# Attention scores of a decoder layer as fp32r on two row halves, with TensorE's slot in pairs

**Profile.** The page is one execution under the profiler, slowest core; times in us unless marked ns, Lnnn a source line. Parts: engine busy times, 40 slices in busy tenths (PEclk is TensorE's granted clock), DMA queues, the critical chain, the costliest instruction groups (busy, mean ns, idle before and its releaser), DMA issues.

```text
span 994.4 us, 20451 instructions
## 1 busy us (share of the span) xinstructions
PE 866.7 (87%) x5232; PEld 514.6 (52%) x5233; DVE 680.4 (68%) x1656; ACT 600.7 (60%) x1355; POOL 262.4 (26%) x253
## 2 busy tenths in 40 slices
PE   5639999989999998999999999986249999979996
PEld 2202424435444443443543533445248999979995
DVE  5447778777878877878778788724655555546775
ACT  4205676666676576567667567665136666667772
POOL 4600131220250151142134030030520000025775
PEclk9858999999999999999999999995569999999998
DMA  3691132133233133223325325010233444434554
GB/s 123 138 257 36 56 99 72 38 96 72 52 123 78 45 113 90 52 76 109 79 69 145 92 70 200 3 44 27 106 123 123 127 129 129 132 115 132 174 173 129
DMA packets 91707, 100.49 MB, mean 101 GB/s; under 512 B 14822, under 2 KB 85606, under 8 KB 91366
## 3 DMA queue, kind: packets, MB, share of 16 engines
q1 hardware_dynamic: 85478, 82.70, 29.5%
q0 software_dynamic: 6144, 16.79, 5.5%
HBM read 59.26 MB, written 39.85 MB: 100 GB/s over the span
## 4 chain that ended last, share of the span: by engine, by line
PE 54%; DVE 9%; issue 7%; ACT 4%; DMA 3%; POOL 2%; DVEq 1%; ACTq 0%; POOLq 0%; SPq 0%
PE bank L799 16%; PE bank L546 6%; PE bank L614 6%; PE bank L601 6%; PE bank L521 3%; DVE mneg L1282 3%; PE bank L582 2%; PE bank L810 2%; DMA got<-y_rows,result_now 2%; PE bank L531 2%; PE bank L665 2%; PE bank L837 2%; PE bank L635 2%; PE bank L654 1%; PE bank L623 1%
## 5 line engine op out<-in xcount | busy, mean ns | idle before, releaser
L1282 DVE TENSOR_REDUCE mneg<-bank 128x1 f32<-128x512 f32 x512 | 335.8, 683 | 121.7 <-PE bank L546 120.0
L1027 ACT ACTIVATE probs<-bank 128x512 f32<-128x512 f32 x512 | 284.5, 602 | 222.7 <-PE bank L601 221.5
L546 PE MATMUL bank<-KS,QS 96*128 96x512 bf16 x512 | 203.6, 398 | 21.9 <-DVE mneg L1282 14.8
L601 PE MATMUL bank<-QS,KS 98*128 98x512 bf16 x512 | 196.3, 386 | 18.8 <-DMA QS<-mparts 14.8
L614 PE MATMUL bank<-probs,VO 128*32 128x512 f32 x1024 | 137.8, 610 | 6.3 <-ACT o_sb L973 5.8
L601 PEld LDWEIGHTS bank<-QS,KS 98*128 98x128 bf16 x512 | 50.6, 99 | 155.3 <-ACT probs L1027 74.7
L1933 POOL DMA_INDIRECT got<-y_rows,result_now x64 | 74.4, 1163 | 184.8 <-issue 174.2
L546 PEld LDWEIGHTS bank<-KS,QS 96*128 96x128 bf16 x512 | 50.1, 98 | 114.2 <-DVE mneg L1282 87.3
L1876 POOL DMA_INDIRECT x_rows<-xn,rows_i x64 | 66.7, 1042 | 35.7 <-DVE rows_i L1494 19.1
L1866 POOL TENSOR_TENSOR rstd<-var,minus_half 128x4 f32<-128x4 f32 x16 | 16.4, 1023 | 207.6 <-DVE var L1345 207.6
L799 PE MATMUL bank<-w,xT 128*128 x432 | 71.1, 300 | 0.0
(11 more groups left out here) (138 smaller groups left out, 1252.1 us busy)
## 6 DMA issues: line engine op xcount, KB each, us to landing
qk_parts<-parts SPq DMA_DIRECT2D x32, 384.0 KB, 2.5
QS<-qk_parts SPq DMA_DIRECT2D x192, 64.0 KB, 3.0
KS<-qk_parts SPq DMA_DIRECT2D x192, 64.0 KB, 3.1
xt<-x_rows SPq DMA_DIRECT2D x72, 128.0 KB, 2.0
y_rows<-yt SPq DMA_DIRECT2D x72, 128.0 KB, 1.9
xs<-in_x SPq DMA_DIRECT2D x8, 512.0 KB, 7.6
x_turned<-xrT SPq DMA_DIRECT2D x8, 512.0 KB, 3.1
xs<-x_turned SPq DMA_DIRECT2D x16, 256.0 KB, 4.3
```

Of the source, the lines that this page charges most:

```text
L546: pe.matmul(bank[4 + n % 2][:], QS[par][0:KS_ROWS, m, q * P:(q + 1) * P], KS[par][0:KS_ROWS, m, :], start=True, stop=True).then_inc(mx_rea ...
L601: pe.matmul(bank[n % NSB][:], KS[par][0:KM_ROWS, h, kb * P:(kb + 1) * P], QS[par][0:KM_ROWS, h, :], start=True, stop=True).then_inc(s_read ...
L1027: act.activation(probs[:, s % 2, j, :], bank[(GH * s + j) % NSB][:], ACT.Exp, scale=HD ** -0.5).then_inc(exp_done, 1)
L1282: dve.tensor_reduce(mneg[:, g % 2, m % GH * TB + q:m % GH * TB + q + 1], bank[4 + n % 2][:], AX.X, ALU.max, negate=True).then_inc(max_done, 1)
```

**Starting point.**

| | before |
|---|---|
| time, median of 3 | 996.89 us |
| profiled execution, its own time | 996.2 us |
| its span | 994.4 us |
| mean granted TensorE clock | 0.943 |
| TensorE (PE) busy | 866.7 us, 87% |
| VectorE (DVE) busy | 680.4 us, 68% |
| ScalarE (ACT) busy | 600.7 us, 60% |
| GpSimd (POOL) busy | 262.4 us, 26% |

**Computes.**

```python
qkv = jnp.einsum('bsd,ed->bse', x, qkv_w) + qkv_b
...
scores = jnp.einsum('bhqe,bhke->bhqk', q, k) * scale
attn = jax.nn.softmax(scores, axis=-1)
out = jnp.einsum('bhqk,bhke->bhqe', attn, v)
...
out = jnp.einsum('bsd,ed->bse', out, proj_w) + proj_b
```

**Modification.** q and k are each split into two fp32r parts: ScalarE writes the projection plus bias, as fp32r, straight from the projection's bank, and VectorE writes what is left; the steps on GpSimd and the second one on ScalarE are gone. Three products of parts make a contraction of 48 rows (50 with the maxima). A head takes rows 0 to 49 or 64 to 113 of a stack, so two heads lie beside each other on the two row halves; the weights of the projection are reordered on the host to suit. The stacks are filled straight from the parts in SBUF, without `qk_parts`. TensorE's slot is: two scores (one on each half), two maxima (one on each half), two scores, two maxima, then values and the side work. The heads of the maxima are taken in steps that alternate the halves.

```diff
-PARTS_Q = (0, 0, 0, 1, 1, 2)
-PARTS_K = (0, 1, 2, 0, 1, 0)
+PARTS_Q = (0, 0, 1)
+PARTS_K = (0, 1, 0)
 NS = len(PARTS_Q)
 KS_ROWS = NS * HD
 KM_ROWS = KS_ROWS + 2
+HALF = P // 2
+LOADS = 16 * 2 * 2 * NS
...
-                QS[i] = sb1(f"QS{i}", [P, H, S], BF16)
-                KS[i] = sb1(f"KS{i}", [P, H, S], BF16)
+                QS[i] = sb1(f"QS{i}", [P, H // 2, S], F32R)
+                KS[i] = sb1(f"KS{i}", [P, H // 2, S], F32R)
             VO = [sb1(f"VO{i}", [P, TB, H, 32]) for i in range(2)]
             probs = sb1("probs", [P, 2, GH, S])
-            qk = sb1("qk", [P, 2, S])
-            rest = sb1("rest", [P, 2, S])
-            parts = sb1("parts", [P, 3, 4, S], BF16)
+            parts = [sb1("parts0", [P, 2, 4, S], F32R)]
+            mparts = sb1("mparts", [GH * TB, 2, 2, P], F32R)
+            sb1("gap", [P, S])
...
+        def rows_of(j):
+
+            return j % 2 * HALF
...
-            def scratch_out(a, par, c):
-
-                sp.wait_ge(q3_done, 4 * a + c + 1)
-                apart(sp)
-                if c == 0 and not (isinstance(a, int) and a < 2):
-                    for g in range(NG):
-                        sp.wait_ge(stack_in[g], 16 * 2 * NS * (a - 1))
-                apart(sp)
-                sp.dma_start(scratch[par, :, c].rearrange("n p s -> p n s"), parts[:, :, c, :]
-                             ).then_inc(scr_out, 16)
-
             def stack_load(a, par, g):
 
                 if g == 0:
-                    sp.wait_ge(scr_out, 64 * (a + 1))
+                    sp.wait_ge(lo_done, 4 * (a + 1))
                     apart(sp)
                     if not (isinstance(a, int) and a < 2):
                         sp.wait_ge(s_ready, 64 * (a - 1))
                     apart(sp)
-                for n in range(NS):
-                    for dst, part, c in ((QS, PARTS_Q[n], 0), (KS, PARTS_K[n], 2)):
-                        src = scratch[par, part, c + g // 2].rearrange("(h d) s -> d h s", d=HD)
-                        sp.dma_start(dst[par][n * HD:(n + 1) * HD, g * GH:(g + 1) * GH, :],
-                                     src[:, g % 2 * GH:(g % 2 + 1) * GH, :]
-                                     ).then_inc(stack_in[g], 16)
+                for r in range(2):
+                    at = (2 * g + r) * HD
+                    for n in range(NS):
+                        to = r * HALF + n * HD
+                        for dst, part, c in ((QS, PARTS_Q[n], 0), (KS, PARTS_K[n], 2)):
+                            sp.dma_start(dst[par][to:to + HD, 2 * g:2 * g + 2, :].bitcast(F32),
+                                         parts_of(a)[at:at + HD, part, c:c + 2, :].bitcast(F32)
+                                         ).then_inc(stack_in[g], 16)
...
-                    sp.dma_start(QS[par][KS_ROWS + n:KS_ROWS + n + 1, g * GH:(g + 1) * GH, :],
-                                 mparts[:, g % 2, n, :]).then_inc(mrow_in[g % 2], 16)
+                    for r in range(2):
+                        row = r * HALF + KS_ROWS + n
+                        sp.dma_start(QS[par][row:row + 1, 2 * g:2 * g + 2, :].bitcast(F32),
+                                     mparts[r * 2 * TB:(r + 1) * 2 * TB, g % 2, n, :].bitcast(F32)
+                                     ).then_inc(mrow_in[g % 2], 16)
...
             def max_scores(a, par, m):
 
                 if m % GH == 0:
-                    pe.wait_ge(stack_in[m // GH], 16 * 2 * NS * (a + 1))
-                for q in range(TB):
-                    n = 4 * m + q
+                    pe.wait_ge(stack_in[m // GH], LOADS * (a + 1))
+                for step in range(TB):
+                    n = 4 * m + step
+                    at, q = rows_of(step), m % 2 * 2 + step // 2
 
                     if not (isinstance(a, int) and a == 0 and n < 2):
                         pe.wait_ge(max_done, 64 * a + n - 1)
-                    pe.matmul(bank[4 + n % 2][:], QS[par][0:KS_ROWS, m, q * P:(q + 1) * P],
-                              KS[par][0:KS_ROWS, m, :], start=True, stop=True
+                    pe.matmul(bank[4 + n % 2][:],
+                              QS[par][at:at + KS_ROWS, m // 2, q * P:(q + 1) * P],
+                              KS[par][at:at + KS_ROWS, m // 2, :], start=True, stop=True
                               ).then_inc(mx_ready, 1)
                     yield
 
...
-                h = g * GH + j
-                pe.matmul(bank[n % NSB][:], KS[par][0:KM_ROWS, h, kb * P:(kb + 1) * P],
-                          QS[par][0:KM_ROWS, h, :], start=True, stop=True).then_inc(s_ready, 1)
+                at, i = rows_of(j), 2 * g + j // 2
+                pe.matmul(bank[n % NSB][:],
+                          KS[par][at:at + KM_ROWS, i, kb * P:(kb + 1) * P],
+                          QS[par][at:at + KM_ROWS, i, :], start=True, stop=True
+                          ).then_inc(s_ready, 1)
 
...
-                    for j in range(GH):
-                        scores(b, par, s, j)
-                        next(ahead, None)
-                        if j == 1:
-                            if s > 0:
-                                values(b, par, s - 1)
-                            elif prv:
-                                values(b - 1, 1 - par, SLOTS - 1)
-                            if prv2 and s == 10:
...
+                    for pair in range(GH // 2):
+                        for j in (2 * pair, 2 * pair + 1):
+                            scores(b, par, s, j)
+                        for j in (2 * pair, 2 * pair + 1):
+                            next(ahead, None)
+                    if s > 0:
+                        values(b, par, s - 1)
+                    elif prv:
+                        values(b - 1, 1 - par, SLOTS - 1)
+                    if prv2 and s == 10:
+                        in_end = count_rows(b - 2, in_end)
+                    if prv2 and s in (2, 3):
+                        in_mid = front_transposes(b - 2, 1, s - 2, in_mid)
+                    if prv2 and s == 4:
...
-            def copy_qk(a, c):
+            def high_part(a, c):
                 act.wait_ge(qkmm_done, 4 * a + c + 1)
-                if not (isinstance(a, int) and a == 0 and c < 2):
-                    act.wait_ge(r1_done, 4 * a + c - 1)
-                act.activation(qk[:, c % 2, :], projected(a, c)[:], ACT.Identity,
-                               bias=bqks[:, c:c + 1]).then_inc(qk_done, 1)
-
-            def second_part(a, c):
-                act.wait_ge(r1_done, 4 * a + c + 1)
-                if not (isinstance(a, int) and a == 0):
-                    act.wait_ge(scr_out, 64 * a)
-                act.activation(parts[:, 1, c, :], rest[:, c % 2, :], ACT.Copy).then_inc(q2_done, 1)
+                if c == 0 and not (isinstance(a, int) and a < 2):
+                    for g in range(NG):
+                        act.wait_ge(stack_in[g], LOADS * a)
+                    apart(act)
+                act.activation(parts_of(a)[:, 0, c, :], projected(a, c)[:], ACT.Identity,
+                               bias=bqks[:, c:c + 1]).then_inc(hi_done, 1)
...
-            def first_part(a, c):
-                dve.wait_ge(qk_done, 4 * a + c + 1)
-                if not (isinstance(a, int) and a == 0):
-                    dve.wait_ge(scr_out, 64 * a)
+            def low_part(a, c):
+                dve.wait_ge(hi_done, 4 * a + c + 1)
                 apart(dve)
-                dve.tensor_copy(parts[:, 0, c, :], qk[:, c % 2, :]).then_inc(q1_done, 1)
+                dve.scalar_tensor_tensor(out=parts_of(a)[:, 1, c, :], in0=projected(a, c)[:],
+                                         scalar=bqks[:, c:c + 1],
+                                         in1=parts_of(a)[:, 0, c, :].bitcast(F32),
+                                         op0=ALU.add, op1=ALU.subtract).then_inc(lo_done, 1)
 
...
             def maxima(a, m):
                 g = m // GH
-                for q in range(TB):
-                    n = 4 * m + q
+                for step in range(TB):
+                    n = 4 * m + step
+                    half, i = step % 2, m % GH // 2
+                    at = (2 * half + i) * TB + m % 2 * 2 + step // 2
                     dve.wait_ge(mx_ready, 64 * a + n + 1)
-                    if m % GH == 0 and q == 0 and not (isinstance(a, int) and a == 0 and g < 2):
+                    if m % GH == 0 and step == 0 and not (isinstance(a, int) and a == 0 and g < 2):
                         dve.wait_ge(tm_done, NG * a + g - 1)
-                    dve.tensor_reduce(mneg[:, g % 2, m % GH * TB + q:m % GH * TB + q + 1],
+                    dve.tensor_reduce(mneg[:, g % 2, at:at + 1],
                                       bank[4 + n % 2][:], AX.X, ALU.max, negate=True
                                       ).then_inc(max_done, 1)
-                    yield q
+                    yield step
...
-            def first_rest(a, c):
-                pool.wait_ge(q1_done, 4 * a + c + 1)
-                if not (isinstance(a, int) and a == 0 and c < 2):
-
```

(116 more changed lines are left out.)

**Estimate beforehand.** The prediction took TensorE's slot as the bound, with the second maxima waiting for VectorE's reductions: 996.9 us, plus 31 us for 128 longer slots, minus 5 us at the start, about 1023 us, range 980 to 1058 us.

**Effect.** Change in run time: +17.1%.

| | before | after |
|---|---|---|
| median of 4 runs each | 996.13 us | 1167.2 us (1158.84 to 1171.45) |
| ratio, 95% interval | | 1.1707 (1.1628 to 1.1786) |
| span of the profiled execution | 994.4 us | 1169.6 us |
| mean granted TensorE clock | 0.943 | 0.828 |

The page after: the busy time of the engines, and by 40 equal slices the clock granted to TensorE, in tenths of the full one.

What follows compares the result with a forecast made beforehand.

Steps and rivals of the forecast that it cites:

- The direction: Whole kernel: slower, because the new slot order gives back the saved matmul time; chance of slower 0.71.
- the wait: Second pair of maxima: its second matmul waits for both reductions, 1.28 us, with only two scores between the pairs.
- the slot's sum: One attention slot after the change: 4.8 us of terms plus 0.1 us, so 4.9 against 4.66 us, +31 us on 128 slots.
- a late VectorE: Slots with little side work: they find VectorE late with two more reductions and its own side work, 0.1 us added.
- Side work: TensorE's side work in each slot: estimated at 1.5 us of the remaining 1.9 us, the other 0.4 us being waits.
- The halves run side by side: Score and maxima matmuls on two row halves: they may run side by side, up to 0.9 us less a slot.
- The strongest way to the other side: Halves fully side by side, old waits 0.8 us, side work 1.1 us: slot 4.5 us, about 971 us; chance of faster 0.24.
- The start: Start of the kernel: it loses the round trip of the parts through HBM, -5 us.

**Why the forecast of slower held, and its size did not.**

Medians of the four combinations, with 996 to 998 us before:

| | values between the two pairs | values behind both pairs |
|---|---|---|
| bf16 stacks of 96 rows | 985.6 us | 1085.2 us |
| fp32r on two row halves | 1006.4 us | 1167.2 us (the change) |

**The main cause is the place of the values.** The change put them behind the second pair of maxima. With this one call moved back between the pairs, and all else as changed, the kernel took 1006 us and not 1167: 161 of the 171 us. In the order of the change TensorE's fourth score waits for an exponential and its last maximum for the second reduction of the slot, which ends last. In a slot taken from the trace 2.60 us pass from the first score to the values, for 1.16 us of products, and the 1.0 us of values that would cover most of the difference stands behind the waits. The 161 us hold both the waits and most of the fall of TensorE's clock that came with them.

**The direction and the wait held.** The prediction said that the order gives back what the halves save, because two reductions lie between the second maxima and their banks with nothing to hide them. The trace shows that wait, and the order alone, on bf16, cost 88 us.

**The step that failed first: the slot's sum, 0.24 us more where 0.63 was due.** The prediction added up a slot of 4.9 us (with 0.1 us for a late VectorE) against 4.66 us before. Counted slot by slot, from a slot's first score to the next slot's, the 66 slots at the full clock in both traces went from 4.70 to 5.33 us, +0.63 us. Two terms were too small. From the first score to the values the sum had 2.32 us, and these slots took 2.63 us. One of them, taken from the trace of the changed kernel (2.60 us), says where: 0.84 us to the first reduction (0.72 in the sum), 1.28 us for two reductions (as in the sum), 0.05 us to the weight load of the last maximum (0.1 in the sum), and 0.43 us from there to the values (0.22 in the sum). Side work was set at 1.5 us, from a guess that 0.4 us of the old slot were waits. After the change 2.7 us pass in these slots from the start of the values to the next slot, so there are 1.7 us of side work beside 1.0 us of values, and 8 x 0.22 + 1.0 + 1.7 = 4.46 us of the old 4.70 us: an estimate that leaves about 0.25 us of waits to save on. The fourth score's wait for ScalarE was left out of the sum too, but at the full clock it costs nothing: in all of the 64 such slots with four maxima in them, the last maximum starts within 0.15 us of the second reduction's end.

**The step that was missing: the clock.** The sum held TensorE at the full clock throughout, but in the stretch of the slots the granted clock fell from 0.96 to 0.79. That makes up the rest: 1.30 us a slot in all, 0.63 us of it at the full clock, so about 0.67 us x 128 = 86 us by that estimate. The order alone, on bf16, took 1085 us and the change 1167 us; slots at the full clock in both of these traces differ by only 0.05 us (66 slots), so nearly all of these 82 us lie in slots at the lower clock. Filling the waits with nine idle matmuls a slot brought the clock to 0.94 and the time down to 1120 us, so at least 47 us are shown by a run. Neither the waits nor the halves explain the fall by themselves. From the first slot's start to the last one's, the clock stood at half for 10 us before, for 60 us with the waits on bf16, for 102 us with the halves and the values between the pairs, and for 296 us with both. The halves in the old order, which has waits of its own, had 225 us. The Trainium skill says in "TensorE: Matmul & The Clock Gate", Part 1, that the throttled clock is the default and that activity releases it. The run with the filled waits agrees: more matmuls, higher clock, less time. Which trait of the half-row products lowers the clock (that two share the time of one, their rows, or their type) was not tried and stays open.

**The halves run side by side, but that is worth little here.** The prediction allowed up to 0.9 us a slot for it. Two maxima took 0.40 us where two on bf16 took 0.60 us. Yet with the values between the pairs the fp32r kernel is 21 us slower than the bf16 one, 1006 against 986 us. In the 100 slots at the full clock in both of these traces the two differ by only 0.05 us a slot. The halves finish their products sooner and then wait for VectorE: in 82 of 94 such slots the last maximum starts right behind the second reduction, on bf16 in 18 of 94. The other 27 slots, where the clock had fallen in at least one of the two, are 31 us longer together on fp32r. So the 21 us go with the clock, 0.89 against 0.96. With the old order, where half of the products stand alone on one half, the fp32r kernel took 1122 us: a lone maximum starts 0.34 us after its score, against 0.22 us on bf16, a projection waited 0.91 us for VectorE in one slot, and the clock of its slots is 0.82.

**The strongest way to the other side did not come.** It had the waits of before at 0.8 us; by the estimate above they were about 0.25 us, smaller than the 0.4 us assumed and not larger. The start, set at -5 us, gave 2.4 us: the first reduction begins at 39.0 us and not at 41.4 us.

**What to carry to other kernels.**

Put independent work between a group of matmuls that fills all result banks and the next group that needs them; here the place of one call was worth 100 us on bf16 and 161 us on fp32r. Where such a group waits for another engine, add up the whole chain, from the first matmul to the other engine's start and from its end to the next work: here the two ends took 0.84 and 0.43 us, and the sum had 0.72 and 0.22. Matmul time that is saved inside such a chain can be lost to the same wait, as the 0.05 us a slot of the halves show. And where a change takes TensorE's matmul time away or adds waits, read the granted clock beside the busy time: in the changed kernel the waits were paid for in idle time and again in the clock.

**What the runs showed of the hardware that was not expected.**

Added work can shorten a kernel: nine matmuls more per slot took 47 us off, by way of a granted clock of 0.94 and not 0.79; slots at the full clock in both traces grew by 0.19 us.

Products on the two row halves can pass each other, by their starts in the trace. With the order of before on the halves, so score, maximum, score, maximum in the program, the trace of that run shows two scores starting at 301.23 us and two maxima 0.33 us behind them, at 301.56 us: the second score, on the other half, starts ahead of the first maximum. The Trainium skill says in "TensorE: Matmul & The Clock Gate", Part 3, that matmuls start in program order with no reordering; across the halves this trace shows otherwise. "TensorEngine Tiling (Array Packing)" of the Trainium skill says under Key Properties that different tiles can execute weight loads and matmuls in parallel. The trace agrees: two scores 0.50 us, two maxima 0.40 us.

A single fp32r product of 50 rows and 512 columns is no faster here than bf16 on 98 rows: the maximum behind a lone score starts 0.34 us after it, against 0.22 us.
